# Reordering the first programs: two pairs projected before the second half of the weights, the routers and V's weights

## The diff under test

TensorE and ScalarE project and copy pairs 0 and 1 (slot FIRST) straight after the first half of the weights. The second half of the transposes and the rw product now stand at the end of slot FIRST on TensorE; the roundings of parts 2 and 3 and of V's weights stand at the end of slot FIRST on ScalarE, and that of rw at the end of slot 0. On VectorE the remainders of V's weights and of rw move into slot 0, behind the first masks of scores: wv ahead of the first `keep_values`, rw at the end. Parts 2 and 3 are transposed into the banks ps_o and ps_w, and as the rw product is written to ps_w too, it now waits for all four remainders (`wqk_split, 4`).

```diff
-        w_banks = [ps_s[0][0], ps_s[0][1], ps_s[1][0], ps_s[1][1]]
+        w_banks = [ps_s[0][0], ps_s[0][1], ps_o, ps_w]
@@ TensorE: make_rw
                 pe.wait_ge(const_set, 1)
                 pe.wait_ge(loaded_ffn, 2 * 16)
+
+                pe.wait_ge(wqk_split, 4)
                 nc.tensor.matmul(ps_w[:, 0:LEAVES], fwq[:], rt[:], start=True, stop=True).then_inc(rw_made, 1)
@@ TensorE: scores
                 wait(pe, qk_kept, p + 1, turn, PLOOP)
-                if p == 1:
-                    pe.wait_ge(wqk_split, 4)
@@ TensorE: slot, after project_out
+                if q == FIRST:
+                    transpose_weights(1)
+                    make_rw()
@@ TensorE: prologue
             transpose_weights(0)
             transpose_x(0, None)
-            transpose_weights(1)
-            make_rw()
             run(pe, slot)
@@ VectorE: slot
                 if q == 0:
+                    split_weights(wv_hi[:], wv_lo[:], wv_f[:], wv_rounded, wv_split)
                     keep_values(0, 0, None)
...
                 if q == 0:
+                    split_weights(rw_hi[:], rw_lo[:], ps_w[:, 0:LEAVES], rw_rounded, rw_split)
                     split_out_weights()
@@ VectorE: prologue
             row_stats(0, None)
-            scale_query_bias()
             normalize(0, None)
             split_projection_weights(0)
             split_projection_weights(1)
             split_xt(0, None)
+            scale_query_bias()
             split_projection_weights(2)
             split_projection_weights(3)
-            split_weights(rw_hi[:], rw_lo[:], ps_w[:, 0:LEAVES], rw_rounded, rw_split)
-            split_weights(wv_hi[:], wv_lo[:], wv_f[:], wv_rounded, wv_split)
             dve.wait_ge(mask_made, 1)
             run(dve, slot)
@@ ScalarE: slot, after keep_sum
+                if q == FIRST:
+                    round_projection_weights(2)
+                    round_projection_weights(3)
+                    round_value_weights()
                 if q == 0:
+                    round_rw()
                     keep_lw()
                     round_out_weights()
@@ ScalarE: prologue
             round_projection_weights(0)
             round_projection_weights(1)
-            round_projection_weights(2)
-            round_projection_weights(3)
-            round_rw()
-            round_value_weights()
```

## The computation

```python
m = jnp.mean(x, axis=axis, keepdims=True)
v = jnp.var(x, axis=axis, keepdims=True)
xn = (x - m) / jnp.sqrt(v + eps)
# attention
Q = jnp.einsum('hmd,bsm->bshd', W_Q, residual) + b_Q      # residual is xn here
K = jnp.einsum('hmd,bsm->bshd', W_K, residual) + b_K
V = jnp.einsum('hmd,bsm->bshd', W_V, residual) + b_V
QK = jnp.einsum('bqhd,bkhd->bhqk', Q, K)
QK_masked = jnp.where(causal, -jnp.inf, QK)
soft = jax.nn.softmax(QK_masked / math.sqrt(D_HEAD), axis=-1)
attn = jnp.einsum('bhqk,bkhd->bqhd', soft, V)
# ... multi_head = attn with the heads side by side
attention = jnp.einsum('em,bqe->bqm', W_O, multi_head) + b_O
# tree
q = jnp.einsum('btd,ed->bte', x, Wq)                       # x is xn here
gate = jax.nn.sigmoid(q_flat @ routers.T)
leaf_prob = _leaf_probs(gate)      # product of branch probabilities down 8 levels
ret = (leaf_prob @ leaf_values).reshape(Bv, Tv, d)
tree = jnp.einsum('btd,ed->bte', ret, Wout_w) + Wout_b
```

## Baseline

| what | before |
|---|---|
| time, median of 3 runs | 1036.28 us (1036.11 to 1036.85) |
| time of the profiled execution | 1037.04 us |
| its span | 1035.2 us |
| TensorE matmul busy | 98% of the span |
| weight loads 84%, VectorE 71%, ScalarE 85%, GpSimd 60% | |
| TensorE in the chain that ended last | 97% |
| TensorE starts: transposes of weights, first half | 5.39 us |
| second half, rw product | 8.51, 10.27 us |
| projection of pair 0, of pair 1 | 10.77, 15.14 us |
| scores of pairs 0 and 1, of pairs 2 and 3 | 16.72, 24.35 us |
| values, first and second block | 21.03, 22.75 us |
| TensorE waits within the first 60 us | 6.1 us for the weights' transfer, 5.8 us for ScalarE's copy of a projection, 1.2 us for all else |

### Its profile

How to read it: one execution, slowest core, us unless ns; L and a number is a source line. 1 busy time by engine, 2 the same in 40 slices (tenths; PEclk the granted TensorE clock), 3 DMA queues, 4 the chain that set the end, 5 groups by cost and what they waited for, 6 DMA issues and landing times.

```text
span 1035.2 us, 30681 instructions
## 1 busy us (share of the span) xinstructions
PE 1018.6 (98%) x8982; PEld 870.7 (84%) x8982; DVE 736.6 (71%) x3149; ACT 879.3 (85%) x3049; POOL 625.2 (60%) x907
## 2 busy tenths in 40 slices
PE   6899999999999999999999999999999999999998
PEld 5688888888888888888888888888888888888887
DVE  4777777677777777767767776776777777677664
ACT  4888888888888888888888888888888888888885
POOL 1666566666566656566665666665666566666654
PEclk9899999999999999999999999999999999999999
DMA  4000000000000000000000000000000000000000
GB/s 132 7 7 12 12 6 10 6 11 10 11 5 11 5 10 11 10 6 6 10 11 10 6 10 6 10 10 11 5 11 5 10 11 10 6 6 10 6 7 12
DMA packets 22478, 12.43 MB, mean 12 GB/s; under 512 B 3568, under 2 KB 21744, under 8 KB 22384
## 3 DMA queue, kind: packets, MB, share of 16 engines
q1 hardware_dynamic: 22384, 11.55, 3.9%
HBM read 7.35 MB, written 4.19 MB: 11 GB/s over the span
## 4 chain that ended last, share of the span: by engine, by line
PE 97%; ACT 1%; DMA 1%; issue 0%; SPq 0%; DVE 0%; DVEq 0%; ACTq 0%
PE ps_s L308 19%; PE ps_o L350 18%; PE ps_s L318 16%; PE ps_w L368 9%; PE ps_t L273 8%; PE ps_t L275 6%; PE ps_t L274 6%; PE ps_x L273 4%; PE ps_x L275 4%; PE ps_x L274 4%; PE ps_w L404 2%; PE ps_x L394 1%; PE ps_w L376 1%; DMA bv_b<-in_bv 1%; PE ps_x L412 1%
## 5 line engine op out<-in xcount | busy, mean ns | idle before, releaser
L774 POOL TENSOR_TENSOR p_sb<-p_sb,inv 128x256 f32<-128x256 f32 (+1 forms) x512 | 413.7, 829 | 321.2 <-DVE inv L510 317.1
L674 ACT ACTIVATE p_sb<-p_sb,low 128x128 f32<-128x128 f32 (+1 forms) x1024 | 457.1, 453 | 71.2 <-DVE low L519 70.6
L519 DVE CUSTOM_DVE_ANT_0 p_sb<-ps_s,mask 128x128 f32<-128x128 f32 (+1 forms) x1024 | 301.0, 350 | 139.1 <-PE ps_s L308 128.2
L308 PE MATMUL ps_s<-qk 64*128 64x128 f32 (+1 forms) x2048 | 205.6, 340 | 0.2 <-ACT qk L686 0.2
L674 ACT ACTIVATION_READ_ACCUMULATOR p_sb<-p_sb,low 128x1 f32 x1024 | 201.3, 197 | 0.0
L350 PE MATMUL ps_o<-pt_sb,v_sb 128*64 128x256 f32 (+1 forms) x2048 | 194.7, 332 | 0.2 <-DVE pt_sb L505 0.2
L350 PEld LDWEIGHTS ps_o<-pt_sb,v_sb 128*64 128x64 f32 x2048 | 126.7, 136 | 79.2 <-issue 41.7
L318 PE MATMUL ps_s<-ident,p_sb 128*128 128x128 f32 x1536 | 188.6, 273 | 0.0
L318 PEld LDWEIGHTS ps_s<-ident,p_sb 128*128 128x128 f32 x1536 | 171.1, 140 | 0.3 <-issue 0.3
L308 PEld LDWEIGHTS ps_s<-qk 64*128 64x128 f32 x2048 | 146.7, 189 | 26.3 <-ACT qk L686 6.2
L273 PE MATMUL ps_t<-xt_hi,wqk_hi 128*128 128x256 f32 x512 | 157.7, 308 | 5.8 <-ACT qk L686 5.8
(11 more groups left out here) (85 smaller groups left out, 1400.6 us busy)
## 6 DMA issues: line engine op xcount, KB each, us to landing
xin<-in_x SPq DMA_DIRECT2D x32, 128.0 KB, 2.1
out<-res SPq DMA_DIRECT2D x32, 128.0 KB, 1.8
wqt<-in_wq_t SPq DMA_DIRECT2D x2, 256.0 KB, 3.1
wkt<-in_wk_t SPq DMA_DIRECT2D x2, 256.0 KB, 4.2
wv_f<-in_wv SPq DMA_DIRECT2D x1, 512.0 KB, 5.8
bv_b<-in_bv SPq DMA_DIRECT2D x1, 512.0 KB, 7.7
wo_f<-in_wo SPq DMA_DIRECT2D x1, 512.0 KB, 5.0
lvt<-in_leaf_values_t SPq DMA_DIRECT2D x1, 128.0 KB, 4.2
```

The source lines that it names most:

```text
L308: last = nc.tensor.matmul(ps_s[i][h][:, lo:hi], qk[i][d, 0, t * P:(t + 1) * P], qk[i][d, 1, 0:hi - lo], start=True, stop=True)
L519: last = V.tensor_tensor_reduce(p_sb[p % PBUF][:, h, lo:hi], ps_s[p % 2][h][:, lo:hi], mask[:, lo:hi], 1.0, MASKED, ALU.add, ALU.min, low[ ...
L674: last = A.activation(p_sb[p % PBUF][:, h, lo:hi], p_sb[p % PBUF][:, h, lo:hi], ACT.Exp, bias=low[p % LBUF][:, h, t:t + 1], scale=-1.0, ac ...
L774: last = G.tensor_tensor(s[:, :, lo:hi], s[:, :, lo:hi], r[:, :, t:t + 1].to_broadcast([P, 2, hi - lo]), ALU.mult)
```

## A guess before measuring

The prediction took TensorE to bound the kernel, almost never idle after 36 us. The long wait ending about 2.6 us later gave 1036.3 + 2.6 = 1038.9 us; it expected 1038.8, range 1036.6 to 1040.6.

## On the chip

Run time stayed within half a per cent, up by 0.26%.

| what | before | after |
|---|---|---|
| median | 1036.24 us of 8 runs (1035.66 to 1037.62) | 1038.97 us of 8 runs (1038.15 to 1039.97) |
| ratio | | 1.0026, 95% interval 1.0016 to 1.0035 |
| profiled execution, its span | 1037.04, 1035.2 us | 1038.89, 1037.0 us |

The change makes the kernel 2.7 us slower. The profiled executions lie 1.8 us apart, less than the medians: that of the kernel before took 1037.04 us, 0.8 us more than its median, and that of the changed kernel 1038.89 us, about its median.

A forecast was written before the change was run, and what follows sets the result against it.

The forecast's parts named there:

- the first pairs would be projected from 9.5 us and from 12.1 us: TensorE's early projections: pair 0 at 9.47 us instead of 10.77, pair 1 from 12.1 us instead of 15.14.
- the rw product would start at 16.9 us: TensorE, after the second transposes: rw product waits for part 3's rounding (0.60) and remainder (0.69), until 16.9 us.
- the scores would start at 17.6: TensorE, behind the rw product of about 0.6 us: first scores at 17.6 us instead of 16.72.
- the masks at 19.4 us: VectorE, behind the first scores: masks from 19.4 us instead of 18.56, lasting to about 22.0.
- V's remainder would be exposed, its 1.22 us at its full length: VectorE: the 1.22 us remainder of V's weights comes only behind the masks, having lain in an idle stretch before.
- The values were put at 23.3 us: TensorE: first product with V's weights starts at 23.3 us instead of 21.03; pair 3's projection ends 2.3 us late.
- the scores would be 0.9 us late: TensorE, first scores: 17.6 us instead of 16.72, so 0.9 us late.
- rounding rw in slot 0 adds about 0.3 us: ScalarE: rounding rw (about 0.3 us) comes ahead of the work that leads to TensorE's 3.31 us wait at 31.20.
- nothing behind the long wait would have slack: After TensorE's long wait, ending about 2.6 us later: no slack, so 1036.3 + 2.6 = 1038.9 us.
- the clock could stay low between 20 and 27 us and add 1.3 us: TensorE's clock, 20 to 27 us: new gaps may keep it at its low level longer, adding 1.3 us.
- a changed clock could spare the slow stretch behind the long wait: TensorE, 31.2 to 36.9 us: full clock worth up to 2.8 us, time 1036.3 us; no chance of its own given.

## Afterwards

### Why the kernel got slower, and the prediction was right

The main cause of the 2.7 us is that VectorE makes the remainder of V's weights behind the first masks of scores. TensorE's first product with V's weights (below: the values) needs it, and waits 2.18 us for it; in the kernel before, the remainder was made in an idle stretch of VectorE and nothing waited for it. With it alone put back, the rest of the change left the kernel at ratio 1.0005 (0.9993 to 1.0018), not to be told from the kernel before. Moved alone, in an otherwise untouched kernel, it cost 1.8 us (ratio 1.0017, 1.0008 to 1.0026). Put back in the changed kernel it lowered the ratio from 1.0026 to 1.0005, and put back in a variant with the scores ahead of the rw product from 1.0009 to 0.9987. In a fourth pair, where rw (the product of the tree's query weights and routers) was rounded and split early, it was 1.0023 and 1.0010. So its price is 0.13 to 0.22% of the time, 1.3 to 2.3 us; the medians give 1.3 to 2.1 us.

The second cost is that the rw product stands ahead of the first scores and waits 1.50 us for the remainders of the second half of Q's and K's weights, since it is written to the bank that holds one of these parts. With the scores ahead of it the ratio fell from 1.0026 to 1.0009 and, with V's remainder early too, from 1.0005 to 0.9987: 0.17 to 0.18%, about 1.8 us (1.8 and 2.6 between the medians). That is as much as V's remainder costs; it is called second because the gain of the next paragraph covers most of it. Whether another bank for the rw product would have done as well was not tried.

Against the two stands a gain. With both undone, and with pairs 0 and 1 still projected ahead of the second half of the weights, the kernel was faster than before, at ratio 0.9987 (0.9978 to 0.9996), about 1.3 us. In per cent, starting from the kernel before: -0.13 for the early projections (with what else is left of the change), +0.18 for the late scores, +0.21 for V's remainder. That these make +0.26, the measured change, proves nothing, as each term is the step from one kernel to the next on the way to the changed one. What does say something is the other way round: with V's remainder moved first the terms are +0.22 and +0.17, so within the noise the two costs simply add. The first term is known to 0.09% to either side, about 1 us; each of the others is a difference of two such ratios, partly taken on two chips, and known to about 1.6 us.

The prediction, step by step:

- That the first pairs would be projected from 9.5 us and from 12.1 us: right. They started at 9.56 and 12.23 us.
- That the rw product would start at 16.9 us, behind rounding and remainder of the last part of Q's and K's weights: right, 16.91 us. That the scores would start at 17.6: right, 17.51. It had assumed long matmuls, though, and the masks at 19.4 us; in two traces of the changed kernel the scores ran at their short duration (1.58 us for 16) and the masks started at 18.62 and 18.65, hardly later than the 18.56 of before. In the traces of three variants with the same order on TensorE up to there the scores took 2.72 to 2.94 us and the masks started at 19.72 to 19.87. So the step failed in both traces of the changed kernel, and what it assumed was seen only in variants.
- That V's remainder would be exposed, its 1.22 us at its full length: right in kind. The values were put at 23.3 us and started at 22.64 and 22.66, and at 23.88 in the variant with rw early, whose scores ran long. In the first trace, where the masks were only 0.06 us late, the values were 1.6 us late: that lateness is this step's and not the scores'. The step is worth more than its own duration, since in its new place the product has to wait for all that stands ahead of it on VectorE, masks and reciprocal too: between two kernels that differ only in its place, and whose matmuls took the same times up to there, the product moved by 2.17 us (2.0 beyond the different start).
- That the scores would be 0.9 us late was the net of a gain and a loss. It hid that the early projections by themselves could put the scores at 15.2 us instead of 16.72: with the scores ahead of the rw product they did start at 15.17.
- That rounding rw in slot 0 adds about 0.3 us to TensorE's wait for the copy of a projection, which ended at 31.20 us before (the long wait): it grew from 3.31 to 3.60 us, and was 3.32 in both variants that round rw earlier. The times don't resolve it (ratios 1.0026 and 1.0023).
- That nothing behind the long wait would have slack: right. The changed kernel was 1.88 us late at the end of that wait and 1.81 us at its last matmul, 1000 us later. Another execution of it was 3.68 us late at that wait and 1.32 at the last matmul; there the clock behind the wait was higher, and from 73 us on its distance to the first trace stays at 0.5 us.
- That the clock could stay low between 20 and 27 us and add 1.3 us: this came in one of the two traces of the changed kernel. Its clock was low from about 22.8 to 29.7 us, and that put the end of the long wait 1.8 us later than in the other.
- That a changed clock could spare the slow stretch behind the long wait, save up to 2.8 us and bring the time back to 1036.3 (by the prediction's own sum, 1038.9 less 2.8, it would be 1036.1): the stretch was spared in that same execution, which gave back about 2.3 us, hardly more than the 1.8 just lost. The time did not come back; the medians of two sets of runs were both 1038.97 us.

The predicted 1038.8 us thus met the measured 1038.97 with the right mechanism, but that it did so within 0.2 us is partly luck. The prediction added up 2.6 us (2.3 for the values, 0.3 for rw) to 1038.9; at the end of the long wait the first trace shows 1.88 us of them, as the masks were hardly late. The 0.9 us between that trace's 1.8 and the 2.7 of the medians come from which execution was profiled: that of the kernel before took 0.8 us more than its median. And beside a later set of 25 runs of the kernel before, with a median of 1036.81 instead of 1036.24, the same changed kernel is 2.2 us slower by the medians.

### What to carry to other kernels

When a reordering moves preparatory work of one engine behind the first pieces of the main loop, look at what that engine's queue holds ahead of it, not only at how long the work takes: an operation of 1.2 us that had been done in an idle stretch cost 1.3 to 2.3 us in its new place, in four comparisons with wide intervals. Keep such work in the old idle stretch if it is still idle, and do not let a buffer that is shared for the start-up only (here the bank of the rw product) put a wait ahead of the chain that feeds the other engines: moving the product behind that chain was enough here. A change whose total is a loss can hold a gain: undoing the two misplaced steps and keeping the rest made the kernel 1.3 us faster than before.

### What the runs showed of the hardware

Two executions of one kernel can have TensorE's clock low in different stretches. Both traces here are of the changed kernel; the columns are busy us by engine (matmul, weight load, VectorE, ScalarE, GpSimd), the granted clock, DMA share and GB/s. The first execution:

```profile
20.00:24.00 4.00, 1.39 (x8) 0.75 (x6) 2.61 (x11) 2.76 (x12) 2.50 (x2) 1.00 0.00 0
24.00:28.00 4.00, 3.57 (x26) 2.58 (x27) 2.06 (x7) 1.94 (x5) 0.90 (x2) 1.00 0.00 0
28.00:32.00 4.00, 1.48 (x9) 1.01 (x8) 3.57 (x18) 2.81 (x12) 0.86 (x2) 1.00 0.01 2
32.00:36.00 4.00, 2.92 (x14) 2.70 (x14) 3.38 (x8) 2.75 (x10) 3.00 (x4) 0.52 0.13 36
```

The second:

```profile
20.00:24.00 4.00, 1.80 (x8) 0.95 (x6) 2.25 (x10) 2.79 (x12) 2.50 (x2) 0.85 0.00 0
24.00:28.00 4.00, 3.22 (x12) 2.58 (x13) 1.95 (x6) 0.13 (x1) 0.00 (x0) 0.50 0.00 0
28.00:32.00 4.00, 3.87 (x25) 2.88 (x25) 2.26 (x8) 3.07 (x9) 0.90 (x2) 0.79 0.00 0
32.00:36.00 4.00, 1.12 (x9) 1.12 (x10) 3.80 (x20) 3.55 (x15) 3.06 (x5) 1.00 0.00 2
```

In the first, the clock stayed at 1.00, the 2.4 GHz level, behind the 2.18 us wait for V's remainder and fell to 0.50, the 1.2 GHz level, in the last us of the 3.60 us wait; it was back at about 39 us. In the second it had already fallen just behind the 2.20 us wait for V's remainder, at about 22.8 us. It was back at 1.00 from about 29.7 us and stayed there through the wait of 3.01 us that ended at 34.88. The second execution was 1.8 us later at the end of that wait and still had its last matmul 0.5 us earlier, at 1033.33. These 0.5 us are there from 73 us on, so the high clock behind the wait was worth about 2.3 us. The runs of the kernel before spread from 1033.9 to 1038.3 us on one chip and from 1034.4 to 1038.0 on the other. So one pair of traces can misplace a difference of 2 us here, and the sums above rest on sets of runs.

At the start the record of the granted clock can mislead. The row of the kernel before for the stretch with its first scores:

```profile
16.00:20.00 4.00, 4.00 (x22) 2.95 (x22) 1.34 (x9) 1.59 (x5) 0.00 (x0) 1.00 0.00 0
```

It says 1.00, yet the 16 matmuls of scores at 16.72 took 2.93 us, as they did at 34.06 where the record says 0.50; where it says 1.00 later, in the second execution at 36.51, they took 1.58. So in the first 20 us a record of 1.00 does not tell the level of the clock, and the durations have to be read.

The Trainium skill says in "TensorE: Matmul & The Clock Gate", Part 1, that the same kernel shows a different number of slow matmuls at its start from run to run. No run here shows it for one kernel: at the start the two traces of the changed kernel are alike, with the first 16 matmuls of scores in 1.58 us in both. The traces of three variants with the same order on TensorE up to there had 2.94, 2.72 and 2.72 us. What differs between the two traces is the later stretch, and that was worth about 2 us.
